# Two-byte counts and ones in the cross-partition sum of a graph kernel's top-k bisection

## The diff under test

The tile of counts `CNT` becomes a 16-bit float, a second matrix of ones `ONES16` of the same type is added and filled once, and the matmuls of the bisection and of `add_up` read these two. The sum still goes to a 32-bit PSUM tile. A 16-bit float holds every whole number up to 2048, and a row has 1280 values.

```diff
+COUNTS_EXACT = 2048
 NC1 = NODES + EROW
...
+assert NC1 <= COUNTS_EXACT
...
-        CNT = sb("CNT", [P, 1])
+        CNT = sb("CNT", [P, 1], F16)
+        ONES16 = sb("ONES16", [P, P], F16)
...
             def add_up(h):
 
                 pe.wait_ge(to_pe, h)
-                nc.tensor.matmul(pH[0:DCH, 0:1], ONES[0:DCH, 0:DCH], CNT[0:DCH, :], start=True, stop=True).then_inc(from_pe, 1)
+                nc.tensor.matmul(pH[0:DCH, 0:1], ONES16[0:DCH, 0:DCH], CNT[0:DCH, :], start=True, stop=True).then_inc(from_pe, 1)
...
                     with pe.Fori(0, CALL_BITS[call]) as i:
                         pe.wait_ge(bis, i * 6 + (before * 6 + 2))
-                        nc.tensor.matmul(pH[0:DCH, 0:1], ONES[0:DCH, 0:DCH], CNT[0:DCH, :], start=True, stop=True).then_inc(bis_pe, 1)
+                        nc.tensor.matmul(pH[0:DCH, 0:1], ONES16[0:DCH, 0:DCH], CNT[0:DCH, :], start=True, stop=True).then_inc(bis_pe, 1)
...
             nc.vector.memset(EPS1[:, 0:1], EPS)
+            nc.vector.memset(ONES16[:, :], 1.0)
             nc.vector.memset(EPS1[:, 1:2], EPS * EPS)
```

## The program it belongs to

```python
def pool(di, x, src, dst, ew, emask, k):
    w = pool_w[di]
    score = jax.nn.relu(x @ w / jnp.linalg.norm(w))
    topv, perm = jax.lax.top_k(score, k)
    xk = x[perm] * topv[:, None]
    ...
for i in range(1, DEPTH + 1):
    k = int(math.ceil(RATIO * n_cur))
    x, src, dst, ew, emask, perm = pool(i - 1, x, src, dst, ew, emask, k)
    ...
```

## The kernel as it stood

| what | value |
|---|---|
| median of 3 runs | 8652.56 us (8652.08 to 8657.81) |
| the profiled execution | 8656.69 us, span 8654.8 us |
| mean granted TensorE clock | 0.882 |
| TensorE busy, matmuls | 6626.7 us (77%) |
| VectorE busy | 4545.1 us (53%) |
| ScalarE busy | 3050.2 us (35%) |
| GpSimd busy | 4474.5 us (52%) |

### One profiled run, no edit

The page is one execution under the profiler, slowest core; times in us unless marked ns, Lnnn a source line. Parts: engine busy times, 40 slices in busy tenths (PEclk is TensorE's granted clock), DMA queues, the critical chain, the costliest instruction groups (busy, mean ns, idle before and its releaser), DMA issues.

```text
span 8654.8 us, 123623 instructions
## 1 busy us (share of the span) xinstructions
PE 6626.7 (77%) x23020; PEld 3263.8 (38%) x23020; DVE 4545.1 (53%) x7133; ACT 3050.2 (35%) x6766; POOL 4474.5 (52%) x5110
## 2 busy tenths in 40 slices
PE   5677757743999714999999999998699767767963
PEld 1122223311433212444444444444444443345652
DVE  6623343146543376667667667543666642056652
ACT  0033322311434301444444444433334444345741
POOL 0177738721644202656568768765070567712556
PEclk9899979965999856999999999999799879977985
DMA  0144433205654205445456556543345544344531
GB/s 22 33 135 137 137 103 83 59 22 149 174 154 123 85 0 147 115 120 148 118 120 161 123 126 161 117 94 75 95 107 127 133 126 119 106 131 155 178 115 39
DMA packets 1469397, 968.22 MB, mean 112 GB/s; under 512 B 1042668, under 2 KB 1170262, under 8 KB 1468928
## 3 DMA queue, kind: packets, MB, share of 16 engines
q1 hardware_dynamic: 766360, 554.22, 23.3%
q10 hardware_dynamic: 577370, 277.38, 11.1%
q0 software_dynamic: 125440, 134.09, 8.5%
HBM read 673.85 MB, written 292.73 MB: 112 GB/s over the span
## 4 chain that ended last, share of the span: by engine, by line
PE 48%; issue 17%; POOL 17%; DVE 10%; DMA 2%; SPq 2%; ACT 1%; DVEq 1%; POOLq 1%; ACTq 0%
POOL SCR L398 12%; PE pDH L583 6%; PE pDY L594 6%; PE pY L440 5%; PE pH L431 5%; PE pH L432 4%; PE pGA L413 2%; PE pSC L583 2%; PE pA L348 2%; POOL LKR L398 2%; PE pSE L594 2%; POOL out L1177 1%; DVE SA L328 1%; PE pDH L487 1%; PE pSE L638 1%
## 5 line engine op out<-in xcount | busy, mean ns | idle before, releaser
L398 POOL DMA_INDIRECT SCR<-sums,IST x2744 | 2855.7, 1041 | 1471.1 <-issue 1319.5
L385 POOL COPY IST<-SUMI 128x4 int32 (+1 forms) x784 | 205.8, 263 | 1426.9 <-SPq L230 609.0
L452 ACT ACTIVATE sH<-pH,WED 128x512 f32<-128x512 f32 x588 | 404.2, 687 | 1344.8 <-PE pY L440 1328.6
L602 DVE SCALAR_TENSOR_TENSOR SCR<-pDY,SCR 128x512 f32<-128x512 f32 x560 | 418.1, 747 | 818.7 <-PE pDY L594 816.9
L348 PE MATMUL pA<-IDENT,SA 64*128 64x64 f32 x3528 | 448.2, 256 | 468.5 <-DVE SA L328 270.4
L457 DVE SCALAR_TENSOR_TENSOR X<-pY,WED,X 128x512 f32 (+1 forms) x588 | 439.8, 748 | 673.8 <-PE pY L440 667.9
L413 PE MATMUL pGA<-IDENT,SCR 128*128 128x128 f32 x2940 | 484.2, 291 | 337.6 <-DMA SCR<-sums,IST 251.5
L589 ACT ACTIVATE sDH<-pDH,SCR 128x512 f32<-128x512 f32 x560 | 384.9, 687 | 891.6 <-PE pDH L583 743.7
L583 PE MATMUL pDH<-SCR 128*128 128x512 f32 x1120 | 626.5, 642 | 75.4 <-DVE SCR L602 25.0
L431 PE MATMUL pH<-X,WED 128*128 (+1 forms) x1176 | 634.4, 622 | 30.2 <-ACT sGA L446 29.0
L413 PEld LDWEIGHTS pGA<-IDENT,SCR 128*128 128x128 f32 x2940 | 378.6, 150 | 728.1 <-issue 727.3
(11 more groups left out here) (277 smaller groups left out, 11573.5 us busy)
## 6 DMA issues: line engine op xcount, KB each, us to landing
SCR<-edge_factors SPq DMA_DIRECT2D x980, 128.0 KB
SCR<-dense_and_x_cols SPq DMA_DIRECT2D x394, 256.0 KB, 2.8
dense_and_x_cols<-SCR ACTq DMA_DIRECT2D x392, 256.0 KB, 2.8
sums<-SAT ACTq DMA_DIRECT2D x735, 128.0 KB
SCR<-sums SPq DMA_DIRECT2D x735, 128.0 KB
SCR<-dense_factors SPq DMA_DIRECT2D x396, 128.0 KB
SCR<-sums,IST POOLq DMA_INDIRECT x2744
SK<-keep_row SPq DMA_DIRECT2D x539, 64.0 KB
```

Of the source, the lines that this page charges most:

```text
L398: pool.indirect_dma_start(dest(u, t), None, table, bass.IndirectOffsetOnAxis(IST[:, u, n, t:t + 1], 0)).then_inc(rows_in[u], 16)
L452: nc.scalar.activation(sH[:, :], pH[:, :], ACT.Relu, bias=BE[:, 0:1]).then_inc(eh_relu, 1)
L602: nc.vector.scalar_tensor_tensor(out=COUT[:, h, :] if last else CX[:, h, :], in0=PDY[h][:, :], scalar=CW[:, s, 2 * P + 1:2 * P + 2], in1=C ...
```

## Forecast, written ahead of the run

The prediction took the serial bisection chain in the two top-k stages, where nothing overlaps, as the bound there. It summed 23 + 5 + 1 = 29 us off 8652.56 us, giving 8624 us, range 8610 to 8637 us.

## On the chip

The kernel needs nearly the same time, 0.39% less.

| | before | after |
|---|---|---|
| median of 5 runs | 8652.56 us (8649.6 to 8658.56) | 8618.69 us (8612.26 to 8629.77) |
| profiled execution | 8656.69 us, span 8654.8 us | 8629.77 us, span 8627.9 us |
| mean granted TensorE clock | 0.882 | 0.886 |

The ratio is 0.9961 with a 95% interval of 0.9946 to 0.9975: faster by 33.9 us at the median, and by 22 to 47 us by the interval.

The account below looks back on a forecast made before the run.

Parts of the forecast that it names:

- The gain lies in the top-k stages and all of it counts: Two top-k stages: each bisection step is one chain without overlap, 3.02 us a step, so the end loses whatever the sum loses.
- three sums outside the loops: Sums beyond the 129 of the bisection loops: predicted to add under 1 us to the gain.
- The second pass: TensorE's second load and matmul in each four-byte sum: two-byte operands remove it, 0.18 us x 129 = 23 us.
- the shorter load that remains: Remaining 98-row load in each sum: shorter than four-byte's 0.262 us, by 0.04 us a step, 5 us more; bound 0.1 us.
- The way to the other side: VectorE's count or read-out grows 0.3 us a step, over TensorE's 0.22 us; kernel about 8663 us; chance of slower 0.02.
- The clock could not fall: Top-k stages: the clock is already at its lower level, 0.50 or 1.2 GHz, so less TensorE work can't lower it.

## Afterwards

### Why the prediction was right, and which term was too small

- **The gain lies in the top-k stages and all of it counts: held.** The prediction said that the bisection is one chain, so that what the sum loses the end loses. The two stages together got 31.8 us shorter in the traces, and the kernel 33.9 us by the medians (22 to 47 us by the interval). 129 steps and three sums outside the loops, at 0.245 us each, make 32.3 us. The 1.6 us that are left lie inside the noise.
- **The main cause is that the weights of a four-byte sum, the matrix of ones, cost the time of four runs over its 98 columns, and those of a two-byte sum the time of one.** Each step went from 3.02 us to 2.77 us, and the whole difference lies between the start of the sum and the start of the comparison, 0.53 us before and 0.28 us after; the other 2.49 us of the step are the same. Three runs of 98 columns at one a cycle of 1.2 GHz, the granted clock there, are 3 x 82 = 245 ns. Two experiments bear this out. With the two-byte sum done as two matmuls, with as many records as before the change, the step grew by 0.08 us, the time of one more run of 98 columns; so the number of records explains a third of the gain at most. With the four-byte ones read 128 columns wide, it grew by 0.09 us, where 30 more columns four times over are 4 x 25 ns = 0.10 us. Left open are two things: whether a four-byte sum really loads its ones four times or twice at half the rate, which would take as long, and which of the two operands has to be four-byte for it, as the change made both two-byte.
- **The second pass, put at 0.18 us a step: nearly right, and a little too large.** The prediction took the 0.49 us that the pair of four-byte matmuls covers and subtracted 0.314 us for one alone. That was the right way to price it, by what it adds behind the first: with two two-byte matmuls in each sum the second one added only 0.08 us, though its load record lasted 199 ns. But 0.314 us is a median over first and second matmuls, and the first alone lasts 0.32 us. What is left of the measured 0.245 us after the next term is 0.165 us, or 21.8 us over 132 sums, where the prediction had 23 us and up to 1 us for the three sums outside the loops.
- **The step that was too small: the shorter load that remains, put at 0.04 us a step.** It measured 0.08 us: the first load went from 238 ns to 158 ns, and the matmul with it from 0.32 us to 0.24 us. Over 132 sums that is 10.6 us where the prediction had 5 us. The prediction took a four-byte sum for two passes of one load each and had no mechanism for this term. Each of its two records takes the time of two runs over the columns, so the record that stays also loses one, 82 ns by the clock. With the two measured terms, 21.8 us and 10.6 us, the predicted sum of 29 us becomes 32.3 us, against 33.9 us by the medians. That the second pass was priced some 2 us too high hid a part of this miss, by luck.
- **The way to the other side did not come about.** It was that writing the count as a two-byte float makes VectorE slower by 0.3 us a step. The count takes 1546 ns before and after, and the read-out went from 83 ns to 85 ns.
- **The clock could not fall: held.** The prediction said that less work on TensorE can't lower a clock that is already at its lower level. The granted clock is 0.50, 1.2 GHz, in that stage before and after.
- **The new matrix of ones and its fill, with nothing reading it,** left the step at 3.02 us, and the kernel at a ratio of 0.9995 (0.9986 to 1.0005).

The Trainium skill, page FP8 and Floating Point Precision, section TensorE Precision Notes, says that a true four-byte product takes four passes through the array. The traces agree in time: with one two-byte pass the step lost 0.245 us, three times 0.082 us. The Trainium skill, page TensorE: Matmul & The Clock Gate, section LDWEIGHTS, puts a weight load at its number of columns divided by 1.2, in ns, whatever the number of rows. At 1.2 GHz the runs agree with that for 98 two-byte columns, as one more matmul added 0.08 us. They agree for the four-byte ones if each of the two load records is counted as two loads: 30 more columns made a record 49 ns longer, twice 25 ns. They do not agree for 128 two-byte columns, whose load record was 53 ns shorter than that of 98. That the number of rows does not matter no run here shows.

### What to carry to other kernels

This matmul of one column on a serial chain was paid for mostly by its weight load: with four-byte ones, 30 more columns of weights alone moved the comparison from 0.53 us to 0.63 us behind the start of the sum. So look at the type and the columns of the stationary operand (the weights), not at the one column that streams. Where the values are whole numbers small enough for a 16-bit float, four-byte operands pay for three runs over the weights too many; here that was 0.245 us in each of 132 sums, 0.37% of a kernel whose TensorE is busy elsewhere. Price a pass by what it adds behind the one before, ask what the pass that stays will lose as well, and read both from single records where a median mixes unlike ones.

### What the runs showed of the hardware that the prediction did not have

- A weight load of two-byte ones got shorter when it got wider: 158 ns for 98 columns, 105 ns for 128, both at a granted clock of 0.50. The step fell from 2.77 us to 2.72 us, though 30 of the 128 sums are read by nothing. Why the full width is faster was not taken apart further.
- Each record of a four-byte weight load took the time of two runs over the columns: 30 more columns made it 49 ns longer at 1.2 GHz, twice the 25 ns of one run. The count of records (two) hides that a four-byte sum pays for its weights four times.
